# Causal latent attention with two post-norms: the sums of three heads are turned on VectorE in 32x32 blocks instead of on TensorE

## What was changed

The second copy goes to the last 32 rows of a zeroed 128x128 tile. GpSimd adds the two tiles (slot g+2), and VectorE transposes the result in SBUF (g+4), which turns each 32x32 block by itself, so that partition p holds other queries than before. The inversion moves to g+5. TensorE's turn and ScalarE's copy of it are gone, and no bank is borrowed for them. The output projection takes its 32 columns of queries in the order that undoes the blocks; in the last chunk each half now needs the heads of both halves.

```diff
     TURN_SUMS_AT = {g + 4: n for n, g in enumerate(SUMS_AT)}
-    INVERT_AT = {g + 6: n for n, g in enumerate(SUMS_AT)}
+    ADD_MORE_AT = {g + 2: n for n, g in enumerate(SUMS_AT)}
+    INVERT_AT = {g + 5: n for n, g in enumerate(SUMS_AT)}
...
-        if g in TURN_SUMS_AT:
-            borrow(BANK_S, "s", TURN_SUMS_AT[g])
...
-        more_sums = sb("more_sums", [VW, 2, BT])
+        more_sums = sb("more_sums", [BT, 2, BT])
...
+        LAST_BLOCK = slice(BT - VW, BT)
+        def queries(b, m):
+            return m // VW * BT + b * VW
...
+            pool.memset(more_sums[:], 0.0).then_inc(values_preset, 1)
...
+            def add_more(n):
+                pool.wait_ge(sums_copied, 2 * (n + 1))
+                pool.tensor_tensor(sums[:, n % 2, :], sums[:, n % 2, :], more_sums[:, n % 2, :], ALU.add).then_inc(more_added, 1)
...
             def copy_sums(n):
                 act.wait_ge(p_used, F[LAST_UNIT[n] + 1])
+                act.wait_ge(values_preset, 6)
                 if n >= 2:
                     act.wait_ge(sums_turned, n - 1)
-                act.activation(more_sums[:, n % 2, :], used_bank(BANK_O[n])[0:VW, BT:2 * BT], ACT.Copy).then_inc(sums_copied, 1)
+                    act.wait_ge(more_added, n - 1)
+                act.activation(more_sums[LAST_BLOCK, n % 2, :], used_bank(BANK_O[n])[0:VW, BT:2 * BT], ACT.Copy).then_inc(sums_copied, 1)
                 act.activation(sums[:, n % 2, :], used_bank(BANK_O[n])[:, 0:BT], ACT.Copy).then_inc(sums_copied, 1)
-            def take_sums(n):
-                act.wait_ge(sums_turned, n + 1)
-                if n >= 2:
-                    act.wait_ge(heads_scaled, n - 1)
-                act.activation(turned[:, n % 2, :], used_bank(BANK_S[n])[:, 0:BT], ACT.Copy).then_inc(sums_taken, 1)
...
-            def turn_sums(n):
-                bank = claim(BANK_S[n])
-                pe.wait_ge(sums_copied, 2 * (n + 1))
-                for m in range(0, BT, COL):
-                    mm = pe.matmul(bank[m:m + COL, 0:BT], sums[:, n % 2, m:m + COL], ident_f[:], start=True, stop=False)
-                for m in range(0, BT, COL):
-                    mm = pe.matmul(bank[m:m + COL, BT - VW:BT], more_sums[:, n % 2, m:m + COL], ident_f[0:VW, 0:VW],
-                                   start=False, stop=True)
-                mm.then_inc(sums_turned, 1)
...
-                        i = b * BT + m
+                        i = queries(b, m)
...
             def attend_half(a):
-                pe.wait_ge(heads_copied, HALVES + a + 1)
+                pe.wait_ge(heads_copied, HALVES + 2)
...
-                        i = (2 * a + b) * BT + m
+                        i = queries(2 * a + b, m)
...
+            def turn_sums(n):
+                dve.wait_ge(more_added, n + 1)
+                if n >= 2:
+                    dve.wait_ge(heads_scaled, n - 1)
+                dve.transpose(turned[:, n % 2, :], sums[:, n % 2, :]).then_inc(sums_turned, 1)
+
             def invert(n):
                 k = 3 if TRIPLETS[n][1] < 5 else 1
-                dve.wait_ge(sums_taken, n + 1)
-                if n >= 2:
-                    dve.wait_ge(heads_scaled, n - 1)
+                dve.wait_ge(sums_turned, n + 1)
...
             for g in SLOTS:
+                if g in TURN_SUMS_AT:
+                    turn_sums(TURN_SUMS_AT[g])
                 if g in INVERT_AT:
```

More of the change, by code:

```diff
@@ L141, in postln_block_kernel @@
     free = [(2, ("q", 2)), (3, ("q", 3)), (0, ("w", 0)), (1, ("w", 1))]
-    BANK_T, BANK_V, BANK_M, BANK_S, BANK_H, BANK_ATTEND, BANK_Y, BANK_F, BANK_O = {}, {}, {}, {}, {}, {}, {}, {}, {}
+    BANK_T, BANK_V, BANK_M, BANK_H, BANK_ATTEND, BANK_Y, BANK_F, BANK_O = {}, {}, {}, {}, {}, {}, {}, {}
     def borrow(table, kind, i):
@@ L295, in postln_block_kernel @@
         heads_copied = sem("heads_copied")
-        sums_taken = sem("sums_taken")
+        more_added = sem("more_added")
         whole_copied = sem("whole_copied")
@@ L507, in _ @@
                 pool.memset(v_head[:, s, :, SUM + b:SUM + b + 1], 1.0).then_inc(values_preset, 1)
-            pool.wait_ge(values_preset, 5)
+            pool.memset(more_sums[:], 0.0).then_inc(values_preset, 1)
+            pool.wait_ge(values_preset, 6)
             pool.wait_ge(constants, 7)
@@ L624, in _ @@
                     third_of_whole(PARTS_AT[g - 10])
+                if g in ADD_MORE_AT:
+                    add_more(ADD_MORE_AT[g])
                 if g in SCALE_AT and SCALE_AT[g] < len(TRIPLETS) - 1:
@@ L778, in _ @@
                     copy_sums(COPY_SUMS_AT[g])
-                if g in TURN_SUMS_AT:
-                    take_sums(TURN_SUMS_AT[g])
                 if g in TURN_HEADS_AT:
@@ L805, in claim @@
                 taken = {"t": t_exped, "q": rest_ready, "w": whole_copied, "v": values_copied, "m": max_copied,
-                         "s": sums_taken, "h": heads_copied, "attend": attn_copied, "y": y_copied, "f": ffn_rounded,
+                         "h": heads_copied, "attend": attn_copied, "y": y_copied, "f": ffn_rounded,
                          "o": sums_copied}[kind]
@@ L1046, in _ @@
                     project_values(c)
-                if g in TURN_SUMS_AT:
-                    turn_sums(TURN_SUMS_AT[g])
                 if g in TURN_HEADS_AT:
```

## The computation

```python
Q = (x @ Wq.T).reshape(b, t, 16, 8)
latent_k = x @ Wk_down.T                    # (1, 2048, 64)
latent_v = x @ Wv_down.T
q_lat = einsum('bthd,hdl->bthl', Q, q_to_latent)
logits = einsum('bthl,bsl->bhts', q_lat, latent_k) / sqrt(64)
attn = softmax(where(causal, logits, -1e30))
heads = einsum('bhtl,hld->bthd', einsum('bhts,bsl->bhtl', attn, latent_v), v_up)
x = layernorm(x + heads.reshape(b, t, 128) @ Wout.T)
x = layernorm(x + fp8(x) @ fp8(ffn_weight).T + ffn_bias)
```

## Where the time went without the edit

| | |
|---|---|
| time, median of 3 runs | 461.54 us (461.06 to 461.95) |
| the profiled execution | 461.04 us, span 459.3 us |
| busy: TensorE, ScalarE, VectorE, GpSimd | 430.9 us (94%), 386.6 us (84%), 379.9 us (83%), 178.4 us (39%) |
| chain that ended last | TensorE 68%, ScalarE 15%, VectorE 9%, issue 5% |
| granted TensorE clock | 0.991 of full speed |

### One profiled run, no edit

One profiled execution on the slowest core, in us unless ns is written; L12 is line 12 of the kernel. 1 busy time (PEld: TensorE's weight loads), 2 busy tenths in 40 slices (PEclk: granted clock), 3 DMA queues, 4 the chain that ended last, 5 costly groups with the idle time before them and its releaser, 6 DMA issues.

```text
span 459.3 us, 25725 instructions
## 1 busy us (share of the span) xinstructions
PE 430.9 (94%) x11004; PEld 286.9 (62%) x11004; DVE 379.9 (83%) x841; ACT 386.6 (84%) x818; POOL 178.4 (39%) x508
## 2 busy tenths in 40 slices
PE   8798989999999999999999999899999999999970
PEld 4575557666666676666666675676666666767550
DVE  6797789798989988989888898799898998988017
ACT  5687878899999788898989897798998998989962
POOL 7575546659763222822531311125426111112101
PEclk9999999999999999999999999999999999999996
DMA  5454231122231200200202002000100100000000
GB/s 168 113 154 129 65 85 45 57 59 68 55 84 55 65 4 4 54 4 24 69 5 66 4 4 56 4 3 3 55 5 23 29 5 3 4 4 4 3 4 23
DMA packets 13169, 19.10 MB, mean 42 GB/s; under 512 B 2044, under 2 KB 9588, under 8 KB 13056
## 3 DMA queue, kind: packets, MB, share of 16 engines
q1 hardware_dynamic: 12408, 16.60, 13.4%
q0 software_dynamic: 416, 0.70, 0.8%
q10 hardware_dynamic: 232, 0.16, 0.1%
HBM read 11.63 MB, written 4.19 MB: 34 GB/s over the span
## 4 chain that ended last, share of the span: by engine, by line
PE 68%; ACT 15%; DVE 9%; issue 5%; DMA 1%; POOL 1%; ACTq 0%; DVEq 0%; POOLq 0%
PE t_bank L871 21%; PE t_bank L878 19%; PE s_all L852 19%; ACT probs L712 11%; DVE tile_max L1137 5%; ACT q_aug L729 3%; PE t_bank L938 1%; PE t_bank L818 1%; DVE masked_scores L1150 1%; PE t_bank L940 1%; DMA k_aug<-k_parts_dram 1%; DMA q2l_sb<-in_q2lT 1%; PE t_bank L930 1%; PE t_bank L960 1%; PE t_bank L949 1%
## 5 line engine op out<-in xcount | busy, mean ns | idle before, releaser
L712 ACT ACTIVATE probs<-t_bank 128x512 f32<-128x512 f32 (+3 forms) x640 | 318.1, 534 | 46.0 <-PE t_bank L871 30.3
L871 PE MATMUL t_bank<-q_aug,k_aug 99*32 99x512 bf16 (+3 forms) x2560 | 244.5, 349 | 8.2 <-ACT turned L725 2.9
L1137 DVE TENSOR_REDUCE tile_max<-s_all 128x2 f32<-128x1024 f32 x192 | 229.3, 1218 | 27.3 <-PE s_all L852 24.6
L852 PE MATMUL s_all<-k_aug,q_aug 72*32 72x512 bf16 (+3 forms) x2560 | 237.8, 349 | 3.7 <-DVE tile_max L1137 2.6
L878 PE MATMUL t_bank<-probs,v_head 128*32 128x128 f32 x4352 | 234.4, 272 | 1.7 <-POOL probs L538 0.6
L878 PEld LDWEIGHTS t_bank<-probs,v_head 128*32 128x32 f32 x4352 | 142.3, 110 | 62.5 <-issue 6.1
L852 PEld LDWEIGHTS s_all<-k_aug,q_aug 72*32 72x32 bf16 x2560 | 74.7, 96 | 38.4 <-DVE tile_max L1137 27.0
L871 PEld LDWEIGHTS t_bank<-q_aug,k_aug 99*32 99x32 bf16 x2560 | 75.5, 94 | 30.5 <-ACT q_aug L729 9.4
L1150 DVE CUSTOM_DVE_ANT_0 masked_scores<-s_all,mask 128x128 bf16<-128x128 f32 x192 | 85.8, 486 | 10.4 <-PE s_all L852 3.4
L538 POOL TENSOR_SCALAR_AFFINE_SELECT probs<-probs 128x512 f32<-128x512 f32 x64 | 40.8, 638 | 49.3 <-ACT probs L712 33.3
L526 POOL CAST max_parts<-neg_max 128x4 bf16<-128x4 f32 x63 | 12.2, 193 | 119.6 <-DVE neg_max L1156 119.3
(11 more groups left out here) (130 smaller groups left out, 249.5 us busy)
## 6 DMA issues: line engine op xcount, KB each, us to landing
q_aug<-q_parts_dram SPq DMA_DIRECT2D x14, 288.0 KB
k_aug<-k_parts_dram SPq DMA_DIRECT2D x42, 96.0 KB
k_aug<-k_aug SPq DMA_DIRECT2D x12, 108.0 KB
q_parts_dram<-q_parts SPq DMA_DIRECT2D x10, 128.0 KB, 2.5
k_parts_dram<-k_parts SPq DMA_DIRECT2D x10, 128.0 KB, 2.7
xT_sb<-in_xT SPq DMA_DIRECT2D x4, 256.0 KB, 3.6
x_sb<-in_x SPq DMA_DIRECT2D x16, 64.0 KB, 3.1
out<-z SPq DMA_DIRECT2D x3, 256.0 KB, 2.6
```

What stands on the lines that cost most here:

```text
L712: act.activation(probs[:, p + o:p + CW], used_bank(BANK_T[g])[:, o:CW], ACT.Exp).then_inc(t_exped, 1)
L852: mm = pe.matmul(s_bank[i % S_RING][m:m + COL, 0:w], q_aug[0:ROWS, u % Q_RING, r * BT + m:r * BT + m + COL], keys, start=True, stop=c > 0)
L871: mm = pe.matmul(bank[m:m + COL, o:CW], k_aug[0:MAXED, j // BC, h, j % BC * BT + m:j % BC * BT + m + COL], q_aug[0:MAXED, u % Q_RING, o:CW ...
L1137: dve.tensor_reduce(tile_max[:, u % M_RING, r:r + 2, cc], scores, AX.X, ALU.max).then_inc(s_reduced, 1)
```

## Forecast, written ahead of the run

TensorE was taken to bound the kernel where the change acts. Terms: -11.7 us for turns removed, +4 given back, -1 for banks freed earlier, so -8.7 us and 452.8 us, range 449.0 to 458.5.

## Measured

Faster: a run takes 1.4% less time than it did.

| | before | after |
|---|---|---|
| time, median of 4 runs each | 461.75 us (461.06 to 462.53) | 456.13 us (454.09 to 456.69) |
| ratio | | 0.9855, 95% interval 0.981 to 0.99 |
| the profiled execution | 461.04 us, span 459.3 us | 456.69 us, span 454.9 us |
| busy: TensorE, ScalarE, VectorE, GpSimd | 430.9, 386.6, 379.9, 178.4 us | 424.6, 384.1, 382.5, 188.5 us |
| chain that ended last | TensorE 68%, ScalarE 15%, VectorE 9%, GpSimd 1% | TensorE 60%, VectorE 14%, ScalarE 12%, GpSimd 4% |

The kernel is 5.6 us faster, inside the range, 3.3 us slower than the point.

A forecast was written before the change was run, and what follows sets the result against it.

The forecast's parts named there:

- TensorE bounds the long chunks: Between 130 and 440 us TensorE sets the pace: busy 118.15 of 120 us, then 186.88 of 190 us.
- 23 x 0.51 = 11.7 us: In the loop, 23 of TensorE's 24 turns of the sums go, at 0.51 us each: 11.7 us saved.
- stalls had been expected: First stage: VectorE sometimes waits for copy and addition, needed two slots earlier; within the about 4 us given back.
- banks freed earlier: Whole kernel: score tiles no longer share their banks with the turned sums, a gain of 1 us.
- GpSimd has room: GpSimd can take the 24 added additions, each under 0.5 us.
- VectorE's give-back: About 4 us lost: part of VectorE's 7 us of transposes returning to TensorE through score banks, plus VectorE's stalls.
- near zero: At the end, a somewhat shorter addition and transpose offset the first half projection's wait for the second half's copy.
- The strongest way to the other side: VectorE, stalled 0.4 us a triplet plus 0.3 us transposes, sets the pace: some 466 us; chance of slower 0.10.

## Review

### Why the prediction was right, and 3.3 us too hopeful

**Main cause.** The kernel got 5.6 us faster because TensorE's program lost 23 turns of the sums from its loop, in stretches that TensorE sets. In the two longest chunks of queries, which got 2.5 and 2.9 us shorter, TensorE's busy time fell by 6.1 us. With the turn's matmuls and the bank they take put back, unread and with all the rest of the change in place, the kernel took 465.13 us against 456.63 us for the unaltered changed kernel measured beside it: 8.5 us, more than the whole gain, even if up to 2.2 us of it is a longer wait for a bank (3.8 against 1.6 us) in that run. All else in the change together is a loss of some 1 to 3 us, since the kernel with the matmuls back was slower than the one before (465.13 against 462.2 us, ratio 1.0044).

**Right: TensorE bounds the long chunks.** The sum began with 23 x 0.51 = 11.7 us. Where one turn was followed in TensorE's stream it cost 0.56 us, and in the two longest chunks, with 13 turns gone, TensorE was busy 0.47 us less for each and the chunks got 0.41 us shorter for each.

**Better than thought: chunk 0.** In this first and shortest chunk stalls had been expected. It gained 4.1 us with 4 turns, 1 us a turn. Only 1.4 us of it is TensorE's busy time. Before, its matmuls had waited 2.9 us there for ScalarE to copy the turned sums out of their bank, one of four that all uses share; after, nothing waits for that. The forecast had set 1 us, for the whole kernel, for banks freed earlier. With the matmuls put back and no copy the chunk still got 3.1 to 3.5 us longer, 1.9 us of it TensorE's busy time, so the two parts are not cleanly separated.

**Wrong: "GpSimd has room".** This is the step that failed in its mechanism. GpSimd was 39% busy over the span, but in chunk 1 it was 53.67 of 84.3 us before and 56.21 of 85.8 us after. There its order, an addition of 0.457 us that waits for ScalarE's copies ahead of the next mask, made TensorE's matmuls wait 2.5 us for masked probabilities, where before only weight loads had waited for them, 1.5 us (4.5 after). TensorE's busy time in the chunk fell by 2.2 us (81.61 to 79.42) and its idle time grew by 3.7 (2.69 to 6.38): the freed time became waiting, 2.5 us for GpSimd and 1.3 more than before for VectorE's reductions. So chunk 1 was 1.4 us longer instead of some 2.5 us shorter (6 turns at 0.41). The addition alone, put into the kernel before, made chunk 1 0.8 us longer; moving the addition behind the masks, with the steps that follow it, won 0.8 us back. In the chain of work that ended last, followed back through the releasers that the profile infers, GpSimd's part of chunk 1 grew from 4.2 to 12.0 us and VectorE's from 9.7 to 25.6, while TensorE's fell from 38.5 to 30.1. With TensorE's turn put back the chunk stayed at 85.61 us and GpSimd's part at 12.0, so it isn't TensorE's time that holds it; leaving the transposes out left it at 85.62. How the rest of the lost gain divides between GpSimd and VectorE's reductions isn't settled.

**Wrong in its place: VectorE's give-back.** About 4 us had been set aside for VectorE's transposes and stalls. The transposes took 309 ns each (the estimate was 0.3 us), yet leaving out all 24 moved chunks 1, 2 and 3 by 0.1, 0.6 and under 0.1 us; chunk 0, at the lower clock for 3.4 us in that trace, got no shorter by estimate either. The timed median fell by 3.3 us all the same, to 453.31 us, and where the rest of that lies isn't shown. The four chunks together gained 8.1 us in the traces, near the 8.7 of the forecast. That is luck in part: chunk 1 lost its gain by another engine than the one thought of, and chunk 0 gained by a wait that the sum had all but left out.

The Trainium skill ("VectorE: DVE Perf Modes", The three transpose paths) says that VectorE turns 32x32 blocks only, where TensorE turns the whole, and gives 311 against 390 ns for a 128x128 tile in bf16. The 309 ns here, in f32, agree with the first. What decided here was that TensorE's time was scarce in the long chunks and VectorE's wasn't.

**Mis-sized: the end, "near zero".** From the copy of the last sums to the first residual addition it took 3.88 us before, and 5.52 and 4.92 us in two traces after. The chain through GpSimd and VectorE costs the same as the old one. But it leaves TensorE without work for 2.0 us, and the granted clock fell to 0.50, 1.2 GHz, in that gap in one trace and 0.7 us behind it in the other: in the first the turn of the last heads took 1.98 us instead of 1.12 at full clock. Waiting for both halves added 0.36 us. With 28 idle-time matmuls in that gap the stretch took 4.24 us, and the kernel 453.42 us against 456.63 measured beside it; by the two traces of the changed kernel 0.7 to 1.3 us of these 3.2 are the end; the rest agrees with the varying start told of below, but was not separated. In one trace the stretch took 4.24 us with such a gap and no added work, so the lower clock is not certain to come.

**The strongest way to the other side,** VectorE stalled 0.4 us a triplet, to 466 us, did not come: the addition was done in time, and VectorE's wait for it came to about 1 us in all over the first 22 triplets.

### What to carry to other kernels

Moving work off the engine that bounds a stretch pays what that engine's stream loses there, 0.4 to 0.56 us a turn here, with what it waited for because of that work (2.9 us in the first chunk), and nothing in a stretch where another engine has the last word; so sum by stretches, not by count times cost. An engine that is 39% busy can still have no room just where the work is put: look at what stands behind the new instruction in that engine's order and who waits for it. Where TensorE runs dry near the end, look at the granted clock of the matmuls that follow; a little useless work may be cheaper than the gap, as it was here by an estimated 0.7 to 1.3 us.

### What the runs showed of the hardware that was not expected

The first 12 us run the same TensorE instructions in every kernel here, yet they come in two lengths. The first projections (start, us), before and after:

```profile
5.12 1.06 PE L818 MATMUL t_bank<-xT_sb,wqT_sb 128*32 128x512 f32 x8
```

```profile
5.47 1.93 PE L827 MATMUL t_bank<-xT_sb,wqT_sb 128*32 128x512 f32 x8
```

They took 1.93 us after, as in the second trace of the changed kernel and in the kernel before with the addition alone, and 1.06 us before and with chunk 1's addition moved. Tile 8 then starts at 26.7 to 27.5 us (four traces, full clock from 8.7 to 10.0 us on) or at 24.9 to 25.1 us (four traces, full clock from 3.9 to 4.6 us on). Both lengths come with the change and without it, so it is taken for a spread of 2 us between runs, and a single trace's span must be read with that in mind. The Trainium skill ("TensorE: Matmul & The Clock Gate", Part 1: The HAM clock gate) says that the number of matmuls at the lower clock at the start of a kernel varies from run to run; these rows agree.

ScalarE's second copy of the sums starts 0.29 us after the first in all 24 triplets of the changed kernel (at the last one 437.24, 437.53), and 0.16 to 0.18 us after it before (443.23, 443.40), though both still copy 32x128 and 128x128 elements. What differs is that the first now writes the last 32 partitions and not the first; the cause was not tested.
